# Weights on ScalarE's queue, no fill of BUF, and POOL's transfers issued singly: a graph network on Trainium2

## The chip, the cores and the metric

One core of one Trainium2 chip (trn2). The metric is the device time of one execution in microseconds, lower is better. Before: median 3374.11 of 3 runs (3371.04 to 3375.13).

## The reference

Four graph layers on 100,000 nodes with 128 features, 25,000 edges sorted by destination. After each layer: `x = layernorm(x + layer(x))`.

```python
# L0
u = segment_sum(h[src], dst);  h1 = relu(u @ W.T) + h;  out = layernorm(h1, gamma, beta)
# L1
z = h @ W;  e = leaky_relu(s_src[src] + s_dst[dst]);  alpha = softmax of e over each destination
out = segment_sum(alpha[:, None] * z[src], dst)
# L2
hn = layernorm(h, gamma, beta);  out = hn @ W_self + mean of hn[src] by dst @ W_neigh + b
# L3, on the first 50,000 nodes
msg = h[src] @ W_msg.T + b_msg + edge_embed[type];  messages = segment_sum(msg, dst)
out = gru_cell(messages, h);  zeros for the other nodes
```

A node that receives no edge needs no gather, so layers 0 to 2 of all nodes are computed straight through, and the receiving nodes again in slots.

## The kernel before, in words

Every engine has its own program, written out by hand; semaphores tie them together. The working memory is BUF (128 partitions x 145 x 128 floats), divided into rings.

**Set-up.** SP loads the index lists `dst`, `dst` shifted by one, and `src` in 9 DMAs (L321 to L334), then 19 DMAs of biases and weights (L336 to L348). VectorE waits for all 28 (L738), turns the lists into floats and masks (`idf`), PE transposes them, VectorE writes the per-partition indices `srci`, `sci`, `dgi` (`idx`, L745 to L748). Then the weights are transposed and combined (L751 to L772). The table of edge types `wcE` and the three rows of biases are each split into three bf16 parts (L773 to L780); SP moves the parts to their partitions (L354 to L358). When those nine DMAs have landed, VectorE fills BUF with zeros (L784, step `wcx`). SP's first request for x (L383), ScalarE and PE wait for that step.

**Phase AB** goes over the nodes in 98 steps of 1024 nodes (8 tiles), one step of each stage per engine step, with lags. In step g: SP loads x (`load`, L383), VectorE takes statistics (`bn1`, L796; L937), the arguments of three square roots are put together (`arguments`, L908 to L915), ScalarE takes the roots (`roots`, L1609), VectorE inverts them (`inverse`, L920) and makes the shifts (`shift`, L924; `shifts`, L929). ScalarE applies scale and shift (`xn`, L1603). POOL multiplies the result by gamma (`gamma`, L618, one 128x1024 operation). PE adds it to x and the bias (`y0`), VectorE takes its statistics (`bn2`, L796), ScalarE writes the normalized rows (`hn`, L1618), PE transposes them and multiplies by layer 2's weights, ScalarE copies between the two (`ev`, L1564), VectorE joins the terms (`third`, L957), takes statistics, and ScalarE normalizes (`x3`, L1626). SP stores two tables (L413, L389). ScalarE's order in step i is: hn of step i-4, xn of i-1, root of i, x3 of i-7, ev of i-4. VectorE's step begins with `inverse`, a bn stage, then `shift`.

POOL issues 600 indirect DMAs of 128 rows each beside AB: 200 gathers of source rows (L627), 200 puts of slot numbers (L637), 200 gets (L648). It waits for `idx` (L609), and issues them in groups of four after each multiply, so that one or two groups (four or eight transfers) follow a multiply:

```python
for k in range(ND):
    gamma(k)
    while fetches * ND < 3 * GS * (k + 1):
        ...
        fetches += 1
```

The later phases (layers 0 to 3 in slots, and the last layer's node phases) are not touched, except for one wait of PE ahead of the last one.

Of the kernel before, what the change touches and what calls it, by code (L numbers as in the profile page):

```python
# [7 lines left out]
BF16 = mybir.dt.bfloat16  # L8
ALU = mybir.AluOpType
# [4 lines left out]
P = 128  # L14
D = 128
# [4 lines left out]
TYPES = 9  # L20
CNT = TYPES + 1
R = 4
# [52 lines left out]
def unrolled(steps, stages):  # L75

    stages = [(o, body, (more + [0])[0]) for o, body, *more in stages]
    lag = max(o + more for o, _, more in stages)
    for i in range(steps + lag):
        for o, body, more in stages:  # L80
            if 0 <= i - o < steps + more:
                body(i - o, (i - o) % R)


def gnn_program(nc, x, src, dst, etype, w0, gamma0, beta0, w1, attn, gamma2, beta2, w_self, w_neigh, b2,
                w_msg, b_msg, embed, w_ih, w_hh, b_ih, b_hh, out):
    N, E = x.shape[0], src.shape[0]
    T = -(-E // (8 * P)) * 8
    HT = T // 2
# [15 lines left out]
    with ctx:  # L105
# [3 lines left out]
        def sem(name):  # L109
            return ctx.enter_context(nc.semaphore(name))  # L110
# [74 lines left out]
        def flat(t):  # L185
            return t.rearrange("p a b -> p (a b)")

        def c(k, n=1):
            return col[:, k:k + n]
# [8 lines left out]
        loaded, bounce, homes = sem("loaded"), sem("bounce"), sem("homes")  # L198
        pool_pass = sem("pool_pass")
        V = Steps(sem("dve_steps"),  # L200
                  "idf idx cen embc parts wcx one0 dots seqv ends cntr a0 a2 cnt b0 b2 exa d0 d2 take one1 rdeg")
# [34 lines left out]
        def finish(eng, name, but=()):  # L236

            q = ph[name]
            for k, n in q.end.items():
                if k in but or (isinstance(k, tuple) and k[0] in but):  # L240
                    continue
                eng.wait_ge(rg[k[0]][k[1]] if isinstance(k, tuple) else st[k], n)
# [30 lines left out]
        def raw(k, n=1):  # L273
            return BUF[:, k:k + n, :]
# [6 lines left out]
        wcE_f, wcE_g = flat(BUF[0:TYPES, 56:59, :]), flat(BUF[0:TYPES, 59:62, :])  # L281
        wcE_p = flat(BUF[0:TYPES, 62:67, :]).bitcast(BF16)[:, 0:9 * D].rearrange("p (k w) -> p k w", k=3)
# [36 lines left out]
        def _(sp):  # L319
# [3 lines left out]
            def ids(k, v, a0):  # L323

                n = E - a0
                full = n // D
                sp.dma_start(RI[0:HT, k, 0, :], v[a0:a0 + HT * D].rearrange("(p d) -> p d", d=D)).then_inc(loaded, 16)
                sp.dma_start(RI[0:full - HT, k, 1, :],
                             v[a0 + HT * D:a0 + full * D].rearrange("(p d) -> p d", d=D)).then_inc(loaded, 16)
                sp.dma_start(RI[full - HT:full - HT + 1, k, 1, 0:n - full * D],  # L330
                             v[a0 + full * D:E].rearrange("(p d) -> p d", p=1)).then_inc(loaded, 16)
# [3 lines left out]
            with nc.allow_non_contiguous_dma(reason="biases as columns"):  # L335
                for k, v in ((G2, gamma2), (B2, beta2), (BM, b_msg), (A1, attn[0:D]), (A2, attn[D:2 * D])):  # L336
                    sp.dma_start(c(k), v.rearrange("(p o) -> p o", o=1)).then_inc(loaded, 16)
                sp.dma_start(c(BIH, 3), b_ih.rearrange("(c p) -> p c", p=D)).then_inc(loaded, 16)
                sp.dma_start(c(BHH, 3), b_hh.rearrange("(c p) -> p c", p=D)).then_inc(loaded, 16)
            for k, w in ((R_W0, w0), (R_W1, w1), (R_WS, w_self), (R_WN, w_neigh), (R_WM, w_msg)):  # L340
                sp.dma_start(raw(k)[:, 0, :], w).then_inc(loaded, 16)
            sp.dma_start(w1s[:, :], w1).then_inc(loaded, 16)
            sp.dma_start(raw(R_WIH, 3), w_ih.rearrange("(c p) f -> p c f", p=D)).then_inc(loaded, 16)
            sp.dma_start(raw(R_WHH, 3), w_hh.rearrange("(c p) f -> p c f", p=D)).then_inc(loaded, 16)
            sp.dma_start(raw(R_EMB)[0:TYPES, 0, :], embed).then_inc(loaded, 16)
            sp.dma_start(bias_r[:, 0, :], beta0.rearrange("(o f) -> o f", o=1)).then_inc(loaded, 16)
            sp.dma_start(row[:, :], b2.rearrange("(o f) -> o f", o=1)).then_inc(loaded, 16)
            sp.dma_start(gam_b[:, :], gamma0.rearrange("(o f) -> o f", o=1).to_broadcast([P, D])).then_inc(loaded, 16)  # L348
# [3 lines left out]
            sp.wait_ge(bounce, 32)  # L352
            sp.wait_ge(*V.at("parts"))
            for k in range(3):  # L354
                sp.dma_start(bias3[k:k + 1, :, :], parts[:, k, :, :]).then_inc(bounce, 16)
                for h in range(2):
                    a = (2 * k + h) * TYPES
                    sp.dma_start(wcE6[a:a + TYPES, :], wcE_p[:, k, :]).then_inc(bounce, 16)  # L358
            sp.wait_ge(bounce, 176)

# [40 lines left out]
            sp.wait_ge(*V.at("wcx"))  # L401
            q = ph["AB"]
# [16 lines left out]
            unrolled(q.steps, [(0, load), (7, store12), (9, store3)])  # L419
# [92 lines left out]
            def moved(n):  # L512

                sp.wait_ge(bounce, 176 + 16 * n)
# [43 lines left out]
        def _(pool):  # L558
            g_ = nc.gpsimd

            def hold():

                pool.sem_inc(pool_pass, 1)
# [57 lines left out]
            def source_rows(g):  # L621
                r = g % R
                if q0.old(g):
                    pool.wait_ge(*q0.moved("gat", g - R, r))
                    hold()
                for t in range(4 * g, 4 * g + 4):
                    g_.indirect_dma_start(out=S[:, t, 0:D], out_offset=None, in_=x[:, :],  # L627
                                          in_offset=bass.IndirectOffsetOnAxis(ap=srci[:, t:t + 1], axis=0))\
                        .then_inc(rg["gat"][r], 16)

            def put_homes(g):
                r = g % R
                if qp.old(g):
                    pool.wait_ge(*qp.moved("put", g - R, r))
                    hold()
                for t in range(4 * g, 4 * g + 4):
                    g_.indirect_dma_start(out=home_d[:, :],  # L637
                                          out_offset=bass.IndirectOffsetOnAxis(ap=sci[:, t:t + 1], axis=0),
                                          in_=sid[:, t:t + 1], in_offset=None,
                                          bounds_check=N - 1, oob_is_err=False).then_inc(rg["put"][r], 16)  # L640

            def get_homes(g):
                r = g % R
                if qg.old(g):
                    pool.wait_ge(*qg.moved("get", g - R, r))
                    hold()
                for t in range(4 * g, 4 * g + 4):
                    g_.indirect_dma_start(out=homei[:, t:t + 1], out_offset=None, in_=home_d[:, :],  # L648
                                          in_offset=bass.IndirectOffsetOnAxis(ap=srci[:, t:t + 1], axis=0))\
                        .then_inc(rg["get"][r], 16)  # L650

            fetches = 0
            for k in range(ND):
                gamma(k)
                while fetches * ND < 3 * GS * (k + 1):
                    if fetches < GS:
                        source_rows(fetches)
                    elif fetches < 2 * GS:
                        put_homes(fetches - GS)
                    else:  # L660
                        if fetches == 2 * GS:
                            finish(pool, "HP")
                            hold()
                        get_homes(fetches - 2 * GS)
                    fetches += 1
# [49 lines left out]
        def _(dve):  # L715
# [9 lines left out]
            def do(ins):  # L725

                nonlocal cnt
                ins.then_inc(own, 1)
                cnt += 1
                dve.wait_ge(own, cnt)  # L730

            def step(ins, name, steps=V):

                steps.did(ins, name)
                dve.wait_ge(*steps.at(name))


            dve.wait_ge(loaded, 16 * 28)  # L738
# [10 lines left out]
            dve.wait_ge(*POOL.at("ident"))  # L749

# [21 lines left out]
            do(v.tensor_copy(wcE_f, PS[0:TYPES, 1, 0:3 * D]))  # L772
            for k in range(3):  # L773
                do(v.tensor_copy(wcE_p[:, k, :], wcE_f))
                do(v.tensor_copy(wcE_g, wcE_p[:, k, :]))
                do(v.tensor_tensor(wcE_f, wcE_f, wcE_g, ALU.subtract))
# [5 lines left out]
            dve.wait_ge(bounce, 176)  # L782

            step(v.memset(flat(BUF[:, :, :]), 0.0), "wcx")  # L784

# [164 lines left out]
            def third(g, r):  # L950
# [9 lines left out]
            unrolled(q.steps, [  # L960
                (1, inverse, LATE),
# [291 lines left out]
        def _(pe):  # L1253
# [27 lines left out]
            pe.wait_ge(*V.at("wcx"))  # L1281
            pe.wait_ge(bounce, 176)
# [239 lines left out]
            finish(pe, "G3")  # L1522
            gated("L3")
# [3 lines left out]
        def _(act):  # L1527
            s = nc.scalar
            act.wait_ge(*V.at("wcx"))
# [234 lines left out]
```

## Time and profile before

| | before |
|---|---|
| median of 3 runs | 3374.11 us (3371.04 to 3375.13) |
| the profiled execution, its own time | 3369.56 us |
| its span | 3367.8 us |
| busy over the span | PE 76%, VectorE 86%, ScalarE 75%, POOL 56% |
| first 77 us | PE 10.0 us busy, VectorE 33.0, ScalarE 0, POOL 3.1 |
| first transfer of POOL, first multiply | 92.38 us, 89.88 us |
| last multiply of AB | 1114.51 us |
| AB's last root | 1150.63 us |

"Busy" leaves out DMA issues, register and semaphore instructions. Times in the rows are microseconds from the start of the span unless marked ns. DVE is VectorE, ACT is ScalarE, PEld is PE's weight load, SPq is SP issuing a DMA. PEclk is the TensorE clock granted, as a share of full speed.

### The profile page before, as it was taken

What the parts mean: (1) busy time and instruction counts of PE and PEld (TensorE: products, weight loads), DVE (VectorE), ACT (ScalarE), POOL (GpSimd) and SP (SyncE); (2) the same over time, 40 slices, a digit from 0 to 9 for tenths busy, and PEclk for the clock granted to TensorE, in tenths of its full rate; (3) what the DMA queues carried; (4) which work ended last, traced back from release to release, by engine and by line L of the source; (5) the groups of instructions that cost most, each with busy time, mean ns of one, the idle gap of its engine ahead of it and who ended that gap; (6) DMA issues with size and microseconds to landing.
All of it is one profiled execution on the core that took longest, in us unless ns stands there. A gap on an engine that the chain in (4) does not pass through costs nothing. (4 is left out here: it accounts for less than half of the span.)

```text
span 3367.8 us, 50596 instructions
## 1 busy us (share of the span) xinstructions
PE 2571.0 (76%) x10375; PEld 1468.2 (44%) x10375; DVE 2911.7 (86%) x13068; ACT 2518.3 (75%) x6221; POOL 1887.6 (56%) x1727
## 2 busy tenths in 40 slices
PE   1688888888888677778850567885777888699995
PEld 0354444444444444334420554443666444344442
DVE  4899999999999799869997897998998799677775
ACT  0699999999999678778872346888999788645453
POOL 0777777777777667647762004774000677334445
PEclk7899998899989888889985778997888999899997
DMA  1365655554444434436632994665453455433331
GB/s 45 105 195 182 203 144 149 152 152 152 152 152 156 157 120 142 119 115 173 174 118 65 291 293 139 174 175 168 127 156 126 144 173 174 119 95 97 103 101 55
DMA packets 230394, 490.88 MB, mean 146 GB/s; under 512 B 54642, under 2 KB 113138, under 8 KB 230086
## 3 DMA queue, kind: packets, MB, share of 16 engines
q1 hardware_dynamic: 178886, 410.12, 38.0%
q0 software_dynamic: 51200, 77.54, 10.0%
q14 instruction: 222, 1.82, 0.2%
q8 instruction: 86, 1.41, 0.2%
HBM read 277.95 MB, written 211.32 MB: 145 GB/s over the span
## 5 line engine op out<-in xcount | busy, mean ns | idle before, releaser
L588 POOL DMA_INDIRECT S<-t,homei x600 | 633.4, 1056 | 775.1 <-issue 763.9
L1271 PE MATMUL PS<-BUF,whT 128*128 128x512 f32 x1476 | 694.3, 602 | 3.9 <-ACT BUF L1564 3.9
L1286 PE MATMUL PS<-ident,BUF 128*128 128x128 f32 x2952 | 424.8, 289 | 258.8 <-ACT BUF L1564 81.5
L796 DVE BATCH_NORM_STATS2 st<-BUF 128x6 f32<-128x128 f32 x2952 | 599.6, 274 | 7.9 <-DMA BUF<-in_x_dram 3.9
L1286 PEld LDWEIGHTS PS<-ident,BUF 128*128 128x128 f32 x2952 | 348.4, 149 | 430.3 <-issue 235.9
L1271 PE MATMUL PS<-BUF,ident 128*128 128x512 f32 x984 | 534.1, 669 | 0.0
L1675 ACT ACTIVATE BUF<-BUF,nm,rs 128x128 f32<-128x128 f32 x984 | 392.3, 479 | 50.4 <-DVE nm L997 50.1
L1271 PE MATMUL PS<-bias,ones 3*128 3x512 bf16 x492 | 206.9, 420 | 276.7 <-ACT BUF L1564 108.8
L1271 PE MATMUL PS<-wsc,BUF 128*128 128x128 f32 x1968 | 370.4, 328 | 0.0
L1271 PEld LDWEIGHTS PS<-BUF,whT 128*128 128x128 f32 x1476 | 260.2, 192 | 233.7 <-issue 227.7
L602 POOL DMA_INDIRECT out_dram<-BUF,sci x200 | 196.5, 982 | 264.8 <-ACT BUF L1675 139.6
L1271 PEld LDWEIGHTS PS<-wsc,BUF 128*128 128x128 f32 x1968 | 304.0, 226 | 65.2 <-issue 65.2
L1618 ACT ACTIVATE BUF<-PS,nmj,rsj 128x128 f32<-128x128 f32 x784 | 283.2, 472 | 52.4 <-DVE nmj L924 52.3
L1603 ACT ACTIVATE BUF<-BUF,nmj,rsj 128x128 f32<-128x128 f32 x784 | 314.4, 519 | 4.0 <-DVE nmj L929 4.0
L1626 ACT ACTIVATE BUF<-BUF,nmj,rsj 128x128 f32<-128x128 f32 x784 | 314.1, 513 | 0.0
L618 POOL TENSOR_TENSOR BUF<-BUF,gam_b 128x1024 f32<-128x1024 f32 x98 | 231.1, 2358 | 139.7 <-ACT BUF L1603 138.9
L796 DVE BATCH_NORM_STATS2 st<-PS 128x6 f32<-128x128 f32 x1384 | 288.2, 279 | 21.1 <-PE PS L1271 18.3
L1645 ACT ACTIVATE BUF<-BUF,col 128x1024 f32<-128x1024 f32 (+1 forms) x148 | 148.6, 1004 | 174.5 <-DVE BUF L1039 100.5
L1550 ACT ACTIVATE BUF<-PS,nm,rs 128x128 f32<-128x128 f32 x600 | 217.4, 483 | 77.2 <-DVE nm L818 77.2
L1271 PEld LDWEIGHTS PS<-bias,ones 3*128 3x128 bf16 x492 | 45.3, 92 | 514.8 <-issue 306.9
L1271 PEld LDWEIGHTS PS<-BUF,ident 128*128 128x128 f32 x984 | 180.6, 204 | 198.0 <-issue 198.0
L684 POOL DMA_INDIRECT BUF<-in_x_dram,dgi x200 | 211.3, 1057 | 87.5 <-issue 59.1
(226 smaller groups left out, 4868.6 us busy)
## 6 DMA issues: line engine op xcount, KB each, us to landing
t<-BUF SPq DMA_DIRECT2D x147, 520.0 KB
BUF<-t SPq DMA_DIRECT2D x147, 512.0 KB, 4.2
t<-BUF SPq DMA_DIRECT2D x122, 512.0 KB
BUF<-in_x_dram SPq DMA_DIRECT2D x97, 512.0 KB, 4.3
out_dram<-BUF SPq DMA_DIRECT2D x97, 512.0 KB
BUF<-keep_d SPq DMA_DIRECT2D x50, 512.0 KB, 5.7
BUF<-same_d SPq DMA_DIRECT2D x25, 512.0 KB, 5.9
BUF<-take_d SPq DMA_DIRECT2D x25, 512.0 KB, 4.7
```

The lines of the kernel that those rows point to most:

```text
L588: g_.indirect_dma_start(out=S[:, t, 0:width], out_offset=None, in_=table[:, :], in_offset=bass.IndirectOffsetOnAxis(ap=index[:, t:t + 1], ...
L602: g_.indirect_dma_start(out=table[:, :], out_offset=bass.IndirectOffsetOnAxis(ap=sci[:, g * n + j:g * n + j + 1], axis=0), in_=rows(r)[:, ...
L618: g_.tensor_tensor(row, row, gam_b[:, :].unsqueeze(1).to_broadcast([P, W, D]), ALU.mult)\
L684: g_.indirect_dma_start(out=ring(X_, r)[:, j, :], out_offset=None, in_=x[:, :], in_offset=bass.IndirectOffsetOnAxis(ap=dgi[:, t:t + 1], ax ...
L796: ins = v.bn_stats(stats[:, j, :], src_[:, j, :])
L1271: return te.matmul(o, a, b, start=start, stop=stop)
L1286: ins = te.transpose(o[:, j, :], source[:, j, :], ident[:, :])
L1550: ins = s.activation((rows or (lambda r: ring(O_, r, n)))(r)[:, j, :], source(r)[:, j, :], ACT.Identity, bias=nm2[:, r, j:j + 1], scale=rs ...
L1603: ins = s.activation(xn_ring(r)[:, j, :], ring(X_, r)[:, j, :], ACT.Identity, bias=nmj[:, r, 0, j:j + 1], scale=rsj[:, r, 0, j:j + 1])
L1618: ins = s.activation(wrow(r)[:, j, :], wide(2 * (r % 2))[:, j, :], ACT.Identity, bias=nmj[:, k, 1, j:j + 1], scale=rsj[:, k, 4, j:j + 1])
L1626: ins = s.activation(ring(A3_, r)[:, j, :], ring(A3_, r)[:, j, :], ACT.Identity, bias=nmj[:, k, 2, j:j + 1], scale=rsj[:, k, 2, j:j + 1])
L1675: ins = s.activation(Y(r)[:, j, :], Y(r)[:, j, :], ACT.Identity, bias=nm2[:, r, j:j + 1], scale=rs2[:, r, j:j + 1])
```

## The change

- SP loads the 9 lists only; ScalarE issues the 19 loads of biases and weights at its start. VectorE waits for the lists (semaphore `listed`), and for the weights (`loaded`) after the indices.
- The zero fill of BUF is gone. Step `wcx` is now the copy of the type table; SP asks for x after it, and the splits of the biases follow.
- The type table's split moves into AB (VectorE, step 2), its six DMAs into AB on SP (step 8), its buffers into `gring`.
- The three bias DMAs stand on SP after the second load of x; PE and ScalarE wait for `parts`.
- POOL issues its transfers one by one: 32 of the 600 ahead of the first multiply, and the other 568 spread over the 98 steps.

```diff
-            for k in range(3):
-                sp.dma_start(bias3[k:k + 1, :, :], parts[:, k, :, :]).then_inc(bounce, 16)
-                for h in range(2):
-                    a = (2 * k + h) * TYPES
-                    sp.dma_start(wcE6[a:a + TYPES, :], wcE_p[:, k, :]).then_inc(bounce, 16)
-            sp.wait_ge(bounce, 176)
...
             sp.wait_ge(*V.at("wcx"))
+            sp.wait_ge(bounce, 32)
...
-            unrolled(q.steps, [(0, load), (7, store12), (9, store3)])
+            def send_biases(g, r):
+                sp.wait_ge(*V.at("parts"))
+                for k in range(3):
+                    sp.dma_start(bias3[k:k + 1, :, :], parts[:, k, :, :]).then_inc(bounce, 16)
+            def send_types(g, r):
+                sp.wait_ge(*V.at("split"))
+                for k in range(3):
+                    for h in range(2):
+                        a = (2 * k + h) * TYPES
+                        sp.dma_start(wcE6[a:a + TYPES, :], wcE_p[:, k, :]).then_inc(types, 16)
+            unrolled(q.steps, [(0, load), (1, send_biases, 1 - ND), (8, send_types, 1 - ND), (7, store12), (9, store3)])
+            sp.wait_ge(bounce, 80)
...
-            fetches = 0
+            first = 32
+            for n in range(first):
+                fetch(n)
             for k in range(ND):
                 gamma(k)
-                while fetches * ND < 3 * GS * (k + 1):
...
+                for n in range(first + (3 * T - first) * k // ND, first + (3 * T - first) * (k + 1) // ND):
+                    fetch(n)
...
-            dve.wait_ge(loaded, 16 * 28)
+            dve.wait_ge(listed, 16 * 9)
...
             dve.wait_ge(*POOL.at("ident"))
+            dve.wait_ge(loaded, 16 * 19)
...
-            do(v.tensor_copy(wcE_f, PS[0:TYPES, 1, 0:3 * D]))
-            for k in range(3):
-                do(v.tensor_copy(wcE_p[:, k, :], wcE_f))
-                do(v.tensor_copy(wcE_g, wcE_p[:, k, :]))
-                do(v.tensor_tensor(wcE_f, wcE_f, wcE_g, ALU.subtract))
+            dve.wait_ge(homes, 16)
+            step(v.tensor_copy(wcE_f, PS[0:TYPES, 1, 0:3 * D]), "wcx")
...
-            dve.wait_ge(bounce, 176)
-
-            step(v.memset(flat(BUF[:, :, :]), 0.0), "wcx")
...
             unrolled(q.steps, [
+                (2, split_types, 1 - ND),
                 (1, inverse, LATE),
...
-            pe.wait_ge(*V.at("wcx"))
-            pe.wait_ge(bounce, 176)
+            pe.wait_ge(*V.at("parts"))
+            pe.wait_ge(bounce, 80)
...
             finish(pe, "G3")
+            pe.wait_ge(types, 96)
             gated("L3")
...
-            act.wait_ge(*V.at("wcx"))
+                for k, v in ((G2, gamma2), (B2, beta2), (BM, b_msg), (A1, attn[0:D]), (A2, attn[D:2 * D])):
+                    act.dma_start(c(k), v.rearrange("(p o) -> p o", o=1)).then_inc(loaded, 16)
...
+            act.wait_ge(*V.at("parts"))
```

`fetch(n)` is transfer n of the 600: for every fourth it waits, as before, until the group four groups back has landed; ahead of transfer 400 it waits for all puts. `split_types` holds the nine operations that L773 to L776 were.

## Rows read from the trace of the kernel before

**Rows 1.** Windows, one stretch of AB: busy us (instructions) of each engine, PEclk, DMA share, GB/s

```profile
171.84:1091.22 919.38, 787.39 (x3134) 440.20 (x3133) 884.21 (x5482) 878.96 (x2264) 718.47 (x620) 0.92 0.53 162
```

**Rows 2.** Timeline of the start: start us, duration us, engine, line, operation, out<-in

```profile
9.10 0.29 SPq L330 DMA_DIRECT2D BUF<-in_src_dram  x1
...
17.67 0.36 SPq L348 DMA_DIRECT2D gam_b<-in_L_gnn_gamma_dram  x1
21.02 0.56 DVE L739 CAST BUF<-BUF 100x768 f32<-100x768 int32 x1 [21.02 <-DMA gam_b<-in_L_gnn_gamma_dram]
...
26.18 0.37 DVE L748 TENSOR_SCALAR dgi<-PS 128x200 int32<-128x200 f32 x1
...
40.74 0.55 DVE L772 COPY BUF<-PS 9x384 f32<-9x384 f32 x1
...
49.44 0.17 DVE L781 MEMSET ones<- 3x128 bf16 x1
...
52.59 1.46 SPq L358 DMA_DIRECT2D wcE<-BUF  x2
...
61.27 15.53 DVE L784 MEMSET BUF<- 128x18560 f32 x1 [11.67 <-issue]
76.87 22.52 SPq L383 DMA_DIRECT2D BUF<-in_x_dram  x5
80.69 1.65 DVE L796 BATCH_NORM_STATS2 st<-BUF 128x6 f32<-128x128 f32 x8 [3.89 <-DMA BUF<-in_x_dram]
```

**Rows 3.** Timeline of POOL and ScalarE: multiplies 0, 7 and 8, roots 9, 12 and 96

```profile
89.88 2.34 POOL L618 TENSOR_TENSOR BUF<-BUF,gam_b 128x1024 f32<-128x1024 f32 x1 [86.01 <-ACT BUF L1603]
...
162.13 2.36 POOL L618 TENSOR_TENSOR BUF<-BUF,gam_b 128x1024 f32<-128x1024 f32 x1 [1.31 <-ACT BUF L1603]
...
174.36 2.36 POOL L618 TENSOR_TENSOR BUF<-BUF,gam_b 128x1024 f32<-128x1024 f32 x1
...
171.84 0.38 ACT L1609 ACTIVATE sdj<-arg,zeroc 128x40 f32<-128x40 f32 x1
...
203.40 0.34 ACT L1609 ACTIVATE sdj<-arg,zeroc 128x40 f32<-128x40 f32 x1
...
1091.22 0.36 ACT L1609 ACTIVATE sdj<-arg,zeroc 128x40 f32<-128x40 f32 x1
```

**Rows 4.** Timeline of two steps of AB: ScalarE, then POOL, then VectorE's shift

```profile
499.71 0.33 ACT L1609 ACTIVATE sdj<-arg,zeroc 128x40 f32<-128x40 f32 x1
...
509.74 0.34 ACT L1609 ACTIVATE sdj<-arg,zeroc 128x40 f32<-128x40 f32 x1
...
514.94 2.90 ACT L1618 ACTIVATE BUF<-PS,nmj,rsj 128x128 f32<-128x128 f32 x8 [0.88 <-DVE nmj L924]
...
520.76 0.34 ACT L1609 ACTIVATE sdj<-arg,zeroc 128x40 f32<-128x40 f32 x1
...
499.94 2.35 POOL L618 TENSOR_TENSOR BUF<-BUF,gam_b 128x1024 f32<-128x1024 f32 x1 [1.15 <-ACT BUF L1603]
...
512.50 2.37 POOL L618 TENSOR_TENSOR BUF<-BUF,gam_b 128x1024 f32<-128x1024 f32 x1
...
503.61 0.15 DVE L924 SCALAR_TENSOR_TENSOR nmj<-mvj,rsj 128x8 f32<-128x8 f32 x1
...
513.43 1.47 DVE L924 SCALAR_TENSOR_TENSOR nmj<-mvj,rsj 128x8 f32<-128x8 f32 x1
```

**Rows 5.** Single lines (ns min/median/max), the first 30 us' DMA queue, SP's longest wait

```profile
L627 POOL DMA_INDIRECT S<-in_x_dram,srci x200: 940/944/1146, 92.4 to 430.4; - x100
...
L924 DVE SCALAR_TENSOR_TENSOR nmj<-mvj,rsj x104: 144/184/2923, 86.1 to 1151.4; 128x8 f32<-128x8 f32 x104
...
q1 hardware_dynamic: 4328, 1.67, 24.2%
...
SPq L365 <- PE PS L1271: 833.2, 93, 14.2
```

**Rows 6.** Timeline of layer 0's slots: a transfer of POOL beside VectorE's multiply (L882)

```profile
1204.95 2.01 POOL L684 DMA_INDIRECT BUF<-in_x_dram,dgi  x1 [0.30 <-issue]
```

More of the change, by code:

```diff
@@ L197, in gnn_program @@
         rg = {k: [sem(f"{k}{r}") for r in range(R)] for k in "ldx ldm lda ldc sto st2 gat own put get sct".split()}
-        loaded, bounce, homes = sem("loaded"), sem("bounce"), sem("homes")
+        loaded, listed, bounce, homes, types = sem("loaded"), sem("listed"), sem("bounce"), sem("homes"), sem("types")
         pool_pass = sem("pool_pass")
         V = Steps(sem("dve_steps"),
-                  "idf idx cen embc parts wcx one0 dots seqv ends cntr a0 a2 cnt b0 b2 exa d0 d2 take one1 rdeg")
+                  "idf idx cen embc wcx parts split one0 dots seqv ends cntr a0 a2 cnt b0 b2 exa d0 d2 take one1 rdeg")
         PEQ = Steps(sem("pe_steps"), "ids emb wcx rows cnt0 cntc a0 a2 b0 b2 d0 d2 rdeg")
@@ L280, in gnn_program @@
         parts = flat(BUF[0:1, 44:49, :]).bitcast(BF16)[:, 0:9 * D].rearrange("p (k w d) -> p k w d", k=3, w=3)
-        wcE_f, wcE_g = flat(BUF[0:TYPES, 56:59, :]), flat(BUF[0:TYPES, 59:62, :])
-        wcE_p = flat(BUF[0:TYPES, 62:67, :]).bitcast(BF16)[:, 0:9 * D].rearrange("p (k w) -> p k w", k=3)
+        stage = gring[0:TYPES, :, :, :].rearrange("p a b d -> p (a b d)")
+        wcE_f, wcE_g = stage[:, 0:3 * D], stage[:, 3 * D:6 * D]
+        wcE_p = stage[:, 6 * D:11 * D].bitcast(BF16)[:, 0:9 * D].rearrange("p (k w) -> p k w", k=3)
         part_f = BUF[0:1, 49:52, :]
@@ L326, in ids @@
                 full = n // D
-                sp.dma_start(RI[0:HT, k, 0, :], v[a0:a0 + HT * D].rearrange("(p d) -> p d", d=D)).then_inc(loaded, 16)
+                sp.dma_start(RI[0:HT, k, 0, :], v[a0:a0 + HT * D].rearrange("(p d) -> p d", d=D)).then_inc(listed, 16)
                 sp.dma_start(RI[0:full - HT, k, 1, :],
-                             v[a0 + HT * D:a0 + full * D].rearrange("(p d) -> p d", d=D)).then_inc(loaded, 16)
+                             v[a0 + HT * D:a0 + full * D].rearrange("(p d) -> p d", d=D)).then_inc(listed, 16)
                 sp.dma_start(RI[full - HT:full - HT + 1, k, 1, 0:n - full * D],
-                             v[a0 + full * D:E].rearrange("(p d) -> p d", p=1)).then_inc(loaded, 16)
+                             v[a0 + full * D:E].rearrange("(p d) -> p d", p=1)).then_inc(listed, 16)
             ids(0, dst, 0)
@@ L334, in _ @@
             ids(2, src, 0)
[L335 to L348, printed above, removed]
             sp.wait_ge(*V.at("idf"))
@@ L351, in _ @@
             sp.dma_start(same_d[0:1].rearrange("(p o) -> p o", o=1), zeroc[0:1, :]).then_inc(bounce, 16)
-            sp.wait_ge(bounce, 32)
-            sp.wait_ge(*V.at("parts"))
-            for k in range(3):
-                sp.dma_start(bias3[k:k + 1, :, :], parts[:, k, :, :]).then_inc(bounce, 16)
-                for h in range(2):
-                    a = (2 * k + h) * TYPES
-                    sp.dma_start(wcE6[a:a + TYPES, :], wcE_p[:, k, :]).then_inc(bounce, 16)
-            sp.wait_ge(bounce, 176)
             sp_pass = sem("sp_pass")
@@ L512, in moved @@
             def moved(n):
-                sp.wait_ge(bounce, 176 + 16 * n)
+                sp.wait_ge(bounce, 80 + 16 * n)
             def send(dest, source):
@@ L619, in gamma, with fetch @@
                     .then_inc(st["gm"], 1)
[L621 to L624, printed above, removed]
+            def fetch(n):
+                kind, t = n // T, n % T
+                g, r = t // 4, t // 4 % R
+                q, name = ((q0, "gat"), (qp, "put"), (qg, "get"))[kind]
+                if n == 2 * T:
+                    finish(pool, "HP")
                     hold()
-                for t in range(4 * g, 4 * g + 4):
+                if t % 4 == 0 and q.old(g):
+                    pool.wait_ge(*q.moved(name, g - R, r))
+                    hold()
+                if kind == 0:
                     g_.indirect_dma_start(out=S[:, t, 0:D], out_offset=None, in_=x[:, :],
@@ L629, in source_rows @@
                         .then_inc(rg["gat"][r], 16)
[L631 to L636, printed above, removed]
+                elif kind == 1:
                     g_.indirect_dma_start(out=home_d[:, :],
@@ L640, in put_homes @@
                                           bounds_check=N - 1, oob_is_err=False).then_inc(rg["put"][r], 16)
[L642 to L647, printed above, removed]
+                else:
                     g_.indirect_dma_start(out=homei[:, t:t + 1], out_offset=None, in_=home_d[:, :],
@@ L650, in get_homes @@
                         .then_inc(rg["get"][r], 16)
-            fetches = 0
+            first = 32
+            for n in range(first):
+                fetch(n)
             for k in range(ND):
                 gamma(k)
-                while fetches * ND < 3 * GS * (k + 1):
[L656 to L665, printed above, removed]
+                for n in range(first + (3 * T - first) * k // ND, first + (3 * T - first) * (k + 1) // ND):
+                    fetch(n)
             finish(pool, "HG")
@@ L781, in _, with split_types @@
             step(v.memset(ones3[:, :], 1.0), "parts")
-            dve.wait_ge(bounce, 176)
-            step(v.memset(flat(BUF[:, :, :]), 0.0), "wcx")
+            def split_types(g, r):
+                for k in range(3):
+                    do(v.tensor_copy(wcE_p[:, k, :], wcE_f))
+                    do(v.tensor_copy(wcE_g, wcE_p[:, k, :]))
+                    ins = v.tensor_tensor(wcE_f, wcE_f, wcE_g, ALU.subtract)
+                    if k < 2:
+                        do(ins)
+                step(ins, "split")
             def bn_stage(q, name, stats, source, *needs):
@@ L1528, in _ @@
             s = nc.scalar
-            act.wait_ge(*V.at("wcx"))
+            with nc.allow_non_contiguous_dma(reason="biases as columns"):
+                for k, v in ((G2, gamma2), (B2, beta2), (BM, b_msg), (A1, attn[0:D]), (A2, attn[D:2 * D])):
+                    act.dma_start(c(k), v.rearrange("(p o) -> p o", o=1)).then_inc(loaded, 16)
+                act.dma_start(c(BIH, 3), b_ih.rearrange("(c p) -> p c", p=D)).then_inc(loaded, 16)
+                act.dma_start(c(BHH, 3), b_hh.rearrange("(c p) -> p c", p=D)).then_inc(loaded, 16)
+            for k, w in ((R_W0, w0), (R_W1, w1), (R_WS, w_self), (R_WN, w_neigh), (R_WM, w_msg)):
+                act.dma_start(raw(k)[:, 0, :], w).then_inc(loaded, 16)
+            act.dma_start(w1s[:, :], w1).then_inc(loaded, 16)
+            act.dma_start(raw(R_WIH, 3), w_ih.rearrange("(c p) f -> p c f", p=D)).then_inc(loaded, 16)
+            act.dma_start(raw(R_WHH, 3), w_hh.rearrange("(c p) f -> p c f", p=D)).then_inc(loaded, 16)
+            act.dma_start(raw(R_EMB)[0:TYPES, 0, :], embed).then_inc(loaded, 16)
+            act.dma_start(bias_r[:, 0, :], beta0.rearrange("(o f) -> o f", o=1)).then_inc(loaded, 16)
+            act.dma_start(row[:, :], b2.rearrange("(o f) -> o f", o=1)).then_inc(loaded, 16)
+            act.dma_start(gam_b[:, :], gamma0.rearrange("(o f) -> o f", o=1).to_broadcast([P, D])).then_inc(loaded, 16)
+            act.wait_ge(*V.at("parts"))
             def root(q, name, after, out_, source):
```

## The prediction, written before the changed kernel ran

> **What bounds the kernel now.** I read the page's busy table first: no engine is full over the span, so a mean decides nothing. The diff touches only the start and phase AB, so I cut the time there. The first 77 us are a serial chain with most engines idle. In a long stretch inside AB [rows 1] VectorE and ScalarE are both about 96% busy, POOL 78%, PE 86%.
>
> The start, in order of time [rows 2]: SP issues 9 loads of the lists, then 19 of weights; VectorE begins only when the last has landed (21.02); the indices are done at 26.55; the type table's copy follows at 40.74, the last split ends at 49.6, the DMAs of the split parts keep VectorE waiting to 61.27, the fill of BUF takes 15.53, SP asks for x at 76.87, and the first statistics start at 80.69.
>
> The AB loop [rows 3, 4]: I took each step from one `roots` activation (L1609) to the next. From root 9 (171.84) to root 96 (1091.22) there are 87 steps of 10.57 us on average. They are of two kinds. In a clean one (499.71 to 509.74) ScalarE never waits: 10.03 us, its own work. In the next it waits 0.88 us for `shift` (L924), which VectorE took 1.47 us over instead of 0.15, and the step is 11.02. The reason stands on POOL: its multiply by gamma (L618) ran from 512.50 to 514.87, over the time of L924, and L924 ended with it. It started late because POOL had eight transfers after its previous multiply; after four it is early and waits for ScalarE. Of the 87 steps, 41 are clean; the other 46 average 11.05. So **AB is bound by ScalarE at about 10.01 us, plus a collision with POOL's multiply in every other step.**
>
> **The change part by part.**
>
> *Lists first.* SP's last list load is issued at 9.10 in the trace of before; the last of all took 3.35 us from issue to VectorE's start (17.67 to 21.02) [rows 2]. The same 3.35 gives 12.45. ScalarE's 19 loads now run beside them; all 28 and the first stores keep the 16 DMA engines busy 24.2% of the first 30 us, 7.3 us of work [rows 5], so I take 13.0 (bounds 12.4 and 16). The gain is 8.0. The 19 issues cost ScalarE what they cost SP, 8.6 us (from 9.39, the end of the last list's issue, to 18.03), ending near 10; it is idle then. The wait for them (19 loads) comes after the indices, at 18.5, and adds nothing.
>
> The Trainium skill, DMA: Bandwidth & Descriptors, "Issuing engines are not separate DMA queues", says that loads from two engines interleave on the same DMA engines, and that a second issuer saves issue time only. Were the lists held up by the weights to the upper bound, the sum would be 84.
>
> *No fill, early request.* The type table's copy would end at 41.29 less 8.0, 33.3; SP asks for x there, VectorE starts statistics 3.8 later, at 37.1, just as the bias splits end (4.3 us after the copy). Multiply 0 would be ready 9.2 later (80.69 to 89.88 [rows 2, 3]), at 46.3, against 89.88 before: 43.5 us. What is left of the old wait: three bias DMAs, about 2 us on SP, after its second load. Loads 2 and 3 go out near 39 and are wanted from 48.
>
> *32 transfers early.* They stand ahead of multiply 0 on POOL. They can start when the indices are there: 13.0 + 5.5 = 18.5. One transfer costs 1.25 us (0.94 [rows 5] and 0.30 of issue ahead of it [rows 6]), so 32 end at 58.7 — 12 us later than multiply 0 was ready. **So the start is now set by POOL, not by the fill.** VectorE's casts and two-input operations of the set-up now run beside POOL's transfers. Nearest row: a transfer beside a multiply of VectorE took 2.01 instead of 0.94 [rows 6]. Bounds 0 and 9 us (all such VectorE work between the indices and the last split); I take 2, nearer zero, since hundreds of transfers beside VectorE in AB kept their 0.94 [rows 5]. Multiply 0: 60.7, which is 29.2 ahead.
>
> The Trainium skill, SBUF — State Buffer, "Who interferes with whom", says that VectorE's copies and casts from SBUF to SBUF can keep POOL off a shared port pair, which it needs to write descriptors, for the whole instruction. Were that to apply in full here, the sum would be 80.
>
> *One by one.* After multiply k POOL now issues 5 or 6 transfers (568 over 98 steps: 78 sixes) instead of 4 or 8. POOL's own step is 2.25 + 1.25 n: 12.23 measured for eight (162.13 to 174.36 [rows 3]). For puts it is 2.25 + 1.29 n (12.56 for eight: 499.94 to 512.50) [rows 4]. Six gathers: 9.75; six puts: 9.98; five: 8.5 and 8.7. All are under ScalarE's 10.01, so in the steady state multiply k always starts when ScalarE's rows are ready, ends 2.4 later, and L924 (3.7 after, at 503.61 against 499.94) finds it gone. Each step is clean.
>
> In the ramp, POOL still sets the pace. Multiply 8 falls at 60.7 + 8×2.25 + 46×1.25 = 136.2, against 174.36 before [rows 3]: 38 ahead. POOL gains 0.5 us a step on ScalarE, so they meet about step 12, with one collision of some 2 us on the way. I put root 12 at 163, against 203.40 [rows 3]: **40 us ahead** (bounds 33 and 44).
>
> From root 12 to root 96 before: 84 steps in 887.8. Clean: 84 × 10.01 = 840.8. **47 us more.** Bounds: 20 (over half of the collisions stay) and 50.
>
> *Costed at nothing.* Type splits on VectorE (nine operations, 4.0 us) come in step 2, while VectorE waits for PE's first result, which waits for multiply 0; uncovered: 4 us. Six DMAs of the type table on SP (0.73 each, 4.4 [rows 2]) stand ahead of store 1 and load 9; SP waited 833 us on PE in AB [rows 5]; uncovered: 4.4. PE waits for `types` ahead of the last phase only, and VectorE for `homes` at 33, a store issued before the lists. POOL has six transfers left after its last multiply instead of four, 2.5 us; there it waited longer for PE.
>
> **Sum:** 40 + 47 = 87. The profiled execution took 3369.56 (span 3367.8): 3282.6. The runs' median, 3374.11, lies 4.55 above it, so I predict 3287. Later phases shift whole. A measurement tells about 0.2% (7 us) from no change.
>
> **Rivals.**
>
> 1. *Only the start pays* (0.20). PE takes over: it works 787 of the 919 us at a granted clock of 0.92 [rows 1], 9.05 us of a step, leaving 1 us in a clean one. Or POOL's multiplies stay late and collide as now. Against: PE idles most before ScalarE's copy in clean steps. Gain 40 + 0 to 20: 3314 to 3334.
> 2. *Slower: a lasting collision* (0.03). Six puts leave 0.03 us of slack. If the multiply settles over L924 in every step, steps are like the five in the window in which L924 took 2.2 to 2.9 us (its longest, 2.92 [rows 5]), 12.0 to 12.6 long. Slower begins at a mean of 11.05 (10.57 + 40/84); at 12.3 the loss is 84 × 1.73 − 40 = +105: 3479. Against: a long step lets POOL catch up, which is why these five stand alone.
> 3. *The early transfers cost what they save* (0.05): transfers in the set-up take 2 us each, multiply 0 is at 84, the start gives some 15, and the fewer later ones 47: 3312. For it: the 2.01 row. Against: few transfers of AB are stretched at all [rows 5], and most of the set-up's VectorE operations are shorter than that multiply.
>
> The forecast has 0.72, with its own range 3276 to 3305. For 8 in 10 the range goes down to 3272 (44 + 50, and 8 for parts that I left at nothing) and up to 3325, into rival 1. Faster 0.95, same 0.02, slower 0.03.
>
> **What the next profile would show.** VectorE's first cast near 13; first transfer near 18.7; multiply 0 near 60; no BUF memset. L924 at 0.15 us in nearly all steps after 12; ScalarE's wait for it gone from 40 us; roots 10.0 apart. Wrong if roots stay above 10.3 apart, if PE ends ScalarE's or VectorE's waits in AB, or if multiply 0 stands where its rows are ready (46).

## The result, and the profile after

The changed kernel took 3287.32 us (median of 4 runs, 3284.07 to 3289.57), the kernel before 3372.57 in the same comparison (4 runs): ratio 0.9746, 95% interval 0.9729 to 0.9763. The profiled execution took 3287.87, its span is 3286.1, 81.7 us less than before. So the profile explains 81.7, not the 87 of the sum; the medians lie 85.3 apart.

The start of the changed kernel, from the timeline (start us, duration us, engine, line, operation), beside [rows 2] and the first row of [rows 3]:

```profile
8.47 0.35 SPq L331 DMA_DIRECT2D BUF<-in_src_dram  x1
...
11.03 0.36 ACTq L1525 DMA_DIRECT2D gam_b<-in_L_gnn_gamma_dram  x1
15.01 0.56 DVE L717 CAST BUF<-BUF 100x768 f32<-100x768 int32 x1 [15.01 <-DMA BUF<-in_src_dram]
...
20.82 1.12 POOL L624 DMA_INDIRECT S<-in_x_dram,srci  x1 [16.96 <-DVE dgi L726]
...
35.52 0.84 SPq L361 DMA_DIRECT2D BUF<-in_x_dram  x2
...
37.38 1.08 POOL L624 DMA_INDIRECT S<-in_x_dram,srci  x1 [0.30 <-issue]
...
39.88 1.64 DVE L777 BATCH_NORM_STATS2 st<-BUF 128x6 f32<-128x128 f32 x8
...
45.75 3.18 ACT L1600 ACTIVATE BUF<-BUF,nmj,rsj 128x128 f32<-128x128 f32 x8 [0.76 <-DVE nmj L910]
...
61.43 2.35 POOL L610 TENSOR_TENSOR BUF<-BUF,gam_b 128x1024 f32<-128x1024 f32 x1
```

ScalarE's rows for multiply 0 are ready at 48.9 (45.75 + 3.18); the multiply begins at 61.43, with no wait in brackets, straight behind a transfer. The 32 transfers fill POOL from 20.82 to 61.4. SP asks for x at 35.52 instead of 76.87.

The loop, ScalarE's and POOL's groups from root 12 (163.58) to root 96 (1011.32): busy us, mean ns, then idle us before them and what ended it. The same ScalarE groups in the kernel before, root 12 to root 96, are in the second fence.

```profile
L1600 ACT ACTIVATE BUF<-BUF,nmj,rsj 128x128 f32<-128x128 f32 x673 | 289.3, 744 | 0.0
L1615 ACT ACTIVATE BUF<-PS,nmj,rsj 128x128 f32<-128x128 f32 x672 | 260.0, 691 | 0.0
L1606 ACT ACTIVATE sdj<-arg,zeroc 128x40 f32<-128x40 f32 x85 | 46.7, 550 | 4.2 <-DVE arg L896 4.2
...
L610 POOL TENSOR_TENSOR BUF<-BUF,gam_b 128x1024 f32<-128x1024 f32 x84 | 197.6, 2352 | 37.9 <-ACT BUF L1600 35.4
```

```profile
L1618 ACT ACTIVATE BUF<-PS,nmj,rsj 128x128 f32<-128x128 f32 x672 | 242.8, 472 | 39.1 <-DVE nmj L924 39.1
```

The 39.1 us that ScalarE waited for `shift` are gone, and POOL now waits for ScalarE before 56 of its 84 multiplies. 80 of the 84 steps are under 10.3 us, against 40 before; the mean is 10.09 instead of 10.57. One step is 14.7 long (root 69 to root 70), and the timeline shows how it came about:

```profile
691.45 0.97 POOL L628 DMA_INDIRECT home_d<-sid,sci  x1 [0.30 <-issue]
698.03 0.98 POOL L633 DMA_INDIRECT homei<-home_d,srci  x1 [5.61 <-issue]
...
700.29 2.38 POOL L610 TENSOR_TENSOR BUF<-BUF,gam_b 128x1024 f32<-128x1024 f32 x1
...
738.72 3.05 DVE L910 SCALAR_TENSOR_TENSOR nmj<-mvj,rsj 128x16 f32<-128x16 f32 x1
739.38 2.35 POOL L610 TENSOR_TENSOR BUF<-BUF,gam_b 128x1024 f32<-128x1024 f32 x1
...
747.28 3.00 DVE L896 SCALAR_TENSOR_TENSOR arg<-arg,mvj 128x8 f32<-128x8 f32 x1
747.90 2.35 POOL L610 TENSOR_TENSOR BUF<-BUF,gam_b 128x1024 f32<-128x1024 f32 x1
750.31 0.33 ACT L1606 ACTIVATE sdj<-arg,zeroc 128x40 f32<-128x40 f32 x1 [4.19 <-DVE arg L896]
```

Ahead of the first get, the program makes POOL wait for all puts, 5.6 us. Multiply 64 is then 4.7 us late; POOL recovers a quarter us a step, and on the way back two multiplies land on VectorE's `shifts` (3.05 instead of 0.16) and `arguments` (3.00 instead of 0.17). The second makes ScalarE wait. In the kernel before, a multiply stood between the last put and the first get, and the idle time behind it was 0.94 us:

```profile
777.52 0.98 POOL L637 DMA_INDIRECT home_d<-sid,sci  x1 [0.30 <-DMA home_d<-sid,sci]
778.51 2.37 POOL L618 TENSOR_TENSOR BUF<-BUF,gam_b 128x1024 f32<-128x1024 f32 x1
781.82 1.00 POOL L648 DMA_INDIRECT homei<-home_d,srci  x1 [0.94 <-issue]
```

From AB's last root to the end it is 2216.0 us against 2217.1: the later phases only shifted.

### The profile page after: what moved, and what is told of

The parts are those of the page before. It is cut to its first block and busy times, and to the rows that moved or that the text cites. A ratio compares the mean times of both kernels' runs of the same rounds, so it can differ in the third digit from the quotient of the medians.

```text
span 3286.1 us, 50595 instructions
## 1 busy us (share of the span) xinstructions
PE 2544.2 (77%) x10375; PEld 1460.2 (44%) x10375; DVE 2839.1 (86%) x13067; ACT 2512.6 (76%) x6221; POOL 1883.0 (57%) x1727
## 5 line engine op out<-in xcount | busy, mean ns | idle before, releaser
L1253 PE MATMUL PS<-BUF,ident 128*128 128x512 f32 x984 | 518.4, 652 | 0.0
L1253 PE MATMUL PS<-wsc,BUF 128*128 128x128 f32 x1968 | 363.2, 323 | 0.0
L1600 ACT ACTIVATE BUF<-BUF,nmj,rsj 128x128 f32<-128x128 f32 x784 | 334.0, 715 | 5.8 <-DVE nmj L910 5.8
L1623 ACT ACTIVATE BUF<-BUF,nmj,rsj 128x128 f32<-128x128 f32 x784 | 331.7, 693 | 0.0
L1253 PEld LDWEIGHTS PS<-wsc,BUF 128*128 128x128 f32 x1968 | 297.4, 222 | 64.0 <-issue 64.0
L1615 ACT ACTIVATE BUF<-PS,nmj,rsj 128x128 f32<-128x128 f32 x784 | 301.0, 665 | 7.7 <-DVE nmj L905 7.7
L1561 ACT ACTIVATE BUF<-PS 128x1024 f32<-128x1024 f32 (+1 forms) x271 | 274.0, 1011 | 5.0 <-PE PS L1268 4.2
L1547 ACT ACTIVATE BUF<-PS,nm,rs 128x128 f32<-128x128 f32 x600 | 217.7, 487 | 77.2 <-DVE nm L799 77.2
```

The source lines that it names most:

```text
L1253: return te.matmul(o, a, b, start=start, stop=stop)
L1547: ins = s.activation((rows or (lambda r: ring(O_, r, n)))(r)[:, j, :], source(r)[:, j, :], ACT.Identity, bias=nm2[:, r, j:j + 1], scale=rs ...
L1561: s.activation(dest(r), source, ACT.Copy).then_inc(st[name], 1)
L1600: ins = s.activation(xn_ring(r)[:, j, :], ring(X_, r)[:, j, :], ACT.Identity, bias=nmj[:, r, 0, j:j + 1], scale=rsj[:, r, 0, j:j + 1])
L1615: ins = s.activation(wrow(r)[:, j, :], wide(2 * (r % 2))[:, j, :], ACT.Identity, bias=nmj[:, k, 1, j:j + 1], scale=rsj[:, k, 4, j:j + 1])
L1623: ins = s.activation(ring(A3_, r)[:, j, :], ring(A3_, r)[:, j, :], ACT.Identity, bias=nmj[:, k, 2, j:j + 1], scale=rsj[:, k, 2, j:j + 1])
```

## The experiments

Each ratio is to the kernel before on the same chip; e1 to e4, e5 to e8 and e9 to e12 ran on one chip each. Across chips the ratios are compared; the kernel before differs by up to 10 us between them. e5_after_again is the changed kernel once more. "Multiply 0" and "root 12" are starts in the profile, "mean step" is root 12 to root 96 over 84.

| | ratio, 95% interval | multiply 0 | root 12 | mean step |
|---|---|---|---|---|
| before | 1 | 89.88 | 203.40 | 10.57 |
| changed | 0.9746, 0.9729 to 0.9763 | 61.43 | 163.58 | 10.09 |
| e5_after_again | 0.9750, 0.9733 to 0.9766 | 61.35 | 165.97 | 10.06 |
| e1_groups | 0.9860, 0.9844 to 0.9877 | 61.24 | 172.62 | 10.41 |
| e2_groups_pieces | 0.9820, 0.9804 to 0.9836 | 61.29 | 170.85 | 10.26 |
| e3_fill | 0.9812, 0.9795 to 0.9828 | 75.96 | 179.72 | 10.06 |
| e4_weights_sp | 0.9756, 0.9740 to 0.9773 | 59.52 | 161.69 | 10.06 |
| e6_first20 | 0.9720, 0.9703 to 0.9737 | 49.08 | 151.64 | 10.07 |
| e7_puts_first | 0.9754, 0.9737 to 0.9770 | 64.06 | 168.00 | 10.04 |
| e8_both | 0.9715, 0.9698 to 0.9731 | 48.50 | 151.79 | 10.06 |
| e9_before_single | 0.9857, 0.9841 to 0.9874 | 88.93 | 191.36 | 10.12 |
| e10_groups_first0 | 0.9881, 0.9865 to 0.9898 | 48.76 | 162.60 | 10.57 |
| e11_first0 | 0.9732, 0.9716 to 0.9748 | 48.91 | 151.84 | 10.14 |
| e12_first20_sp | 0.9709, 0.9693 to 0.9725 | 48.87 | 151.42 | 10.07 |

**e1_groups**: groups of four again.

```diff
+            sent = first
             for k in range(ND):
                 gamma(k)
-                for n in range(first + (3 * T - first) * k // ND, first + (3 * T - first) * (k + 1) // ND):
-                    fetch(n)
+                while (sent - first) * ND < (3 * T - first) * (k + 1):
+                    for n in range(sent, sent + 4):
+                        fetch(n)
+                    sent += 4
```

> The changed kernel with one part undone: after the 32 early transfers POOL again issues in groups of four (142 groups over 98 steps, so 45% of the multiplies are followed by eight). Theory (a multiply that starts late lies over VectorE's shift, and the shift stands still until it ends): about 45% of the steps from root 12 to root 96 are 11.0 long, the mean is 10.4 to 10.55, ScalarE waits about 30 to 40 us for the shift, and the time is 3315 to 3328. Rival (it was enough that 568 instead of 600 transfers stand in the loop): the mean stays at 10.1 and the time at 3287.

The mean step went to 10.41, and 38 steps have a `shift` of over 0.5 us; ScalarE waits 26.7 us for it, from root 12 to root 96 (expected 30 to 40):

```profile
L1618 ACT ACTIVATE BUF<-PS,nmj,rsj 128x128 f32<-128x128 f32 x672 | 242.9, 475 | 26.7 <-DVE nmj L908 26.7
```

The grain, not the number of transfers in the loop, brings the collisions back.

**e2_groups_pieces**: e1_groups, and the multiply as four instructions.

```diff
-                g_.tensor_tensor(row, row, gam_b[:, :].unsqueeze(1).to_broadcast([P, W, D]), ALU.mult)\
-                    .then_inc(st["gm"], 1)
+                for a in range(0, W, 2):
+                    ins = g_.tensor_tensor(row[:, a:a + 2, :], row[:, a:a + 2, :],
+                                           gam_b[:, :].unsqueeze(1).to_broadcast([P, 2, D]), ALU.mult)
+                ins.then_inc(st["gm"], 1)
```

> Like e1_groups, but the multiply by gamma is four instructions of 256 columns instead of one of 1024. Theory (VectorE's two-input instruction waits for one whole instruction of POOL): the shift waits 0.6 us at most, ScalarE's wait for it falls below 10 us, the mean step is 10.05 to 10.2 although POOL has as many late multiplies or more, time 3285 to 3300. Rival (it is the lateness of the multiplied rows that costs, not a lock): mean and time as in e1_groups or worse, 3315 to 3335.

One late multiply of it, in the timeline:

```profile
244.82 2.77 POOL L611 TENSOR_TENSOR BUF<-BUF,gam_b 128x256 f32<-128x256 f32 x4
...
245.84 0.48 DVE L910 SCALAR_TENSOR_TENSOR nmj<-mvj,rsj 128x8 f32<-128x8 f32 x1
246.24 0.77 DVE L915 SCALAR_TENSOR_TENSOR nmj<-mvj,rsj 128x16 f32<-128x16 f32 x1
246.38 2.89 ACT L1620 ACTIVATE BUF<-PS,nmj,rsj 128x128 f32<-128x128 f32 x8
```

The multiply is as late as in e1_groups, but `shift` waits for one piece only, and ScalarE starts at once. Its wait for `shift` fell from 26.7 to 0.7 us: VectorE waits for an instruction of POOL, not for the multiplied rows. The whole gain is smaller than expected (10.26, not 10.05 to 10.2): `shifts`, next in line, waits for another piece (over 0.5 us in 39 of the 84 steps), and ScalarE now waits 9.4 us for the arguments. VectorE was busy 9.86 us of a step here, some 0.2 less than ScalarE's 10.04; that it falls behind for want of this slack is argued, not shown.

**e3_fill**: the three bias DMAs, then the fill, and only then SP's request for x; PE and ScalarE wait for the fill too. The lines below are VectorE's part.

```diff
             step(v.memset(ones3[:, :], 1.0), "parts")
+            dve.wait_ge(bounce, 80)
+            step(v.memset(flat(BUF[:, :, :]), 0.0), "wcx")
```

> The changed kernel with the zero fill of BUF back: the three bias DMAs, then the fill, and only then SP's request for x. Theory (the start is set by POOL's 32 early transfers, the fill was covered for 12 to 15 us): statistics 0 near 64 instead of 39.9, multiply 0 near 73.5 instead of 61.4, and the time 5 to 12 us over the changed kernel's, 3292 to 3299. Rival (fill and wait were paid in full): 24 us over, 3311.

Multiply 0 came at 75.96, 14.5 later than in the changed kernel, not the 27 by which root 0 is later (71.50 against 44.66): the 32 transfers did cover half. The total is 0.0066 of the time over the changed kernel's ratio, 22 us with an uncertainty of some 8; the profile shows 15 to the end of AB. That is more than my 5 to 12. I had counted on a ramp (the steps up to root 12, in which POOL sets the pace) that shortens once POOL is ahead, but from multiply 0 to multiply 8 it took 77.2 us against 75.6.

**e4_weights_sp**: ScalarE's 19 loads moved back to SP, behind `ids(2, src, 0)`.

> The changed kernel with the 19 loads of weights and biases back on SP's queue, behind the lists; the separate waits stay. Theory (the start follows the lists, the indices and POOL's 32 transfers; the weights have slack): without ScalarE's loads beside them the lists land 1 to 3 us earlier than 15.0, multiply 0 comes 1 to 3 us earlier than 61.4, and the time is 3284 to 3287: ScalarE's queue gives nothing. Rival (the second queue saves its 8 us of issue): multiply 0 near 68, time 3293 to 3296.

```profile
9.20 0.29 SPq L331 DMA_DIRECT2D BUF<-in_src_dram  x1
...
13.08 0.56 DVE L731 CAST BUF<-BUF 100x768 f32<-100x768 int32 x1 [13.08 <-DMA BUF<-in_src_dram]
...
21.14 0.23 DVE L744 TENSOR_SCALAR cen<-ident 128x128 f32<-128x128 f32 x1 [2.53 <-DMA gam_b<-in_L_gnn_gamma_dram]
...
35.40 0.84 SPq L375 DMA_DIRECT2D BUF<-in_x_dram  x2
```

Without ScalarE's loads beside them the lists are there at 13.08 instead of 15.01, the weights cost a wait of 2.53 later, and SP asks for x at 35.40 instead of 35.52. The total is the changed kernel's within the error. So ScalarE's queue gives nothing measurable. VectorE's start at 13.08, against 21.02 in the kernel before, comes with the weights still on SP's queue: it is the separate wait for the lists that gives it.

**e6_first20**, **e7_puts_first**, **e8_both** (`first = 20`; the first two kinds of transfer exchanged; both).

> The changed kernel with 20 early transfers instead of 32, 580 in the loop. Theory (the start is set by POOL, which stands in front of multiply 0 for 12 transfers longer than the rows need): multiply 0 near 46.5 to 47, 15 us earlier; root 12 12 to 15 earlier, near 150; steps behind it as in the changed kernel (5.92 transfers each, still under ScalarE's 10.0); 11 to 15 us less than e5_after_again. Rival (POOL has to issue the 12 transfers anyway and is as full as ScalarE, so they come back in the loop): the mean step rises by 0.1 or more and 0 to 5 us are left.

> The changed kernel with the 200 puts ahead of the 200 gathers, so that the puts have long landed when the first get asks for them. Theory (POOL's 5.6 us wait at the change made multiply 64 4.7 us late, and the late multiplies lay over VectorE's shifts and arguments 5 steps later): no step over 12 us, 84 steps of 10.03 to 10.06, 3 to 6 us less than e5_after_again. Rival (the long step has another cause, or comes back elsewhere): the mean stays at 10.09.

> 20 early transfers and puts first. If both hold and add: multiply 0 near 47, mean step 10.03 to 10.06, 15 to 20 us less than e5_after_again. If the fuller loop (5.92 transfers, first third puts of 1.28 us) leaves too little room, collisions come back in the first 33 steps and less than 10 us are gained.

With 20 early transfers the multiply waits for ScalarE and starts 12 us sooner (15 were expected), and the mean step stays at 10.07, so the loop has room for the rest:

```profile
49.08 2.34 POOL L610 TENSOR_TENSOR BUF<-BUF,gam_b 128x1024 f32<-128x1024 f32 x1 [2.45 <-ACT BUF L1600]
```

3272.38 against 3283.43 for the changed kernel on the same chip, 11 us. Puts first was a miss: no wait at the change and a mean of 10.04, but puts are slower to issue (1.28 us), the ramp ends 2 us later, and the reference profile (e5_after_again) lost only 2.0 us at the change, not 4.7. It gains nothing (3284.56). Both together: 3271.17, no better than 20 alone.

e6_first20 also shows that the wait at the change has no fixed price. It is longer there than in the changed kernel:

```profile
696.61 0.99 POOL L633 DMA_INDIRECT homei<-home_d,srci  x1 [6.03 <-issue]
```

Yet the next multiply, at 701.39, falls behind `shift` (698.74), and the longest step near it (root 66 to root 67) is 10.48. The cost is 4.7 us in the changed kernel, 2.0 in its second profile and 0.5 here: it depends on what the late multiplies land on.

**e9_before_single**, **e10_groups_first0**, **e11_first0**: the loop's part alone on the kernel before; the start's part alone (groups of four, none early); both, none early.

> The kernel before with one part of the change alone: POOL's 600 transfers one by one over the 98 steps (6 or 7 after each multiply), none early, everything else as before. Theory (grain alone removes the collisions): multiply 0 stays at 89.9, the mean step from root 12 to root 96 falls from 10.57 to 10.05 to 10.15, and the time is 33 to 44 us under before (ratio 0.987 to 0.990). Rival (the 32 early transfers make the room that the loop needs; with 6.12 transfers a step POOL's put steps of up to 11.2 us are over ScalarE's 10.0, so it is late again): mean 10.3 or more, at most 22 us gained.

> The changed kernel's start with POOL's old pattern: no early transfers, groups of four. Theory (the start's parts are worth 43 us by themselves, and the early transfers cost part of it): multiply 0 near 46.5, mean step 10.57 as before, time 40 to 46 us under before (ratio 0.986 to 0.988). Rival (the loop is bound so that a sooner start is lost in a longer loop): less than 30 us.

> The changed kernel with no early transfer, all 600 one by one in the loop. Theory: multiply 0 near 46.5; mean step 10.05 to 10.2, since 6.12 transfers still fit for gathers and gets and are level with ScalarE for puts; 6 to 14 us under the changed kernel (ratio 0.971 to 0.973). Rival (without early transfers POOL becomes the bound): mean 10.3 or more, time at or over the changed kernel's.

The parts add: 1 - 0.9857 and 1 - 0.9881 make 0.0262, and together they give 0.0268. By the ratios the start alone is worth 40 us (38 between the medians, expected 40 to 46), the grain alone 48 (expected 33 to 44). Of these, 37.8 lie between root 12 and root 96, as the theory has it; 12.0 lie ahead of root 12, which the expectation left out. Rows of e9_before_single show a late multiply that costs nothing:

```profile
207.47 2.37 POOL L618 TENSOR_TENSOR BUF<-BUF,gam_b 128x1024 f32<-128x1024 f32 x1
...
201.37 0.38 ACT L1595 ACTIVATE sdj<-arg,zeroc 128x40 f32<-128x40 f32 x1
...
211.38 0.41 ACT L1595 ACTIVATE sdj<-arg,zeroc 128x40 f32<-128x40 f32 x1
...
204.86 0.15 DVE L910 SCALAR_TENSOR_TENSOR nmj<-mvj,rsj 128x8 f32<-128x8 f32 x1
```

The multiply is 6.1 us behind the root here, far later than in the collided steps of [rows 4] (2.8), and the step is 10.01: it falls behind `shift` and ahead of the next arguments. e11_first0 is as good as the changed kernel within the intervals: 32 early transfers add nothing. Of 0, 20 and 32, 20 gave the lowest time, but its interval overlaps that of 0 (0.9720 and 0.9732), and no number between was run.

**e12_first20_sp**: 20 early transfers, weights on SP.

> 20 early transfers, and the weights back on SP's queue. Theory (lists land 2 us sooner without ScalarE's loads, the rows of step 0 do not): multiply 0 near 48, time within 3 us of the version with 20 early transfers (ratio 0.971 to 0.973). Rival (with POOL out of the way the weights' queue now sets the start): 4 to 8 us more than it.

Ratio 0.9709, the lowest of all and equal to e6_first20 and e8_both within the intervals. By the ratios all three are 9 to 14 us under the changed kernel.

## Why the prediction came out, point by point

- **ScalarE bounds AB, plus a collision with POOL's multiply**: shown. Grain alone nearly removes it (e9: 2.9 us of ScalarE's wait for `shift` left of 39.1), grain back restores it (e1: 26.7), cutting the instruction shortens `shift`'s wait to a piece (e2), and a multiply that is later still does no harm (e9).
- **Lists at 13.0**: 15.01, within the bounds. From the last list's issue to VectorE's first cast it is 6.5 us with ScalarE's loads beside them, and 3.9 in e4, where the weights follow behind. The trace agrees with the Trainium skill, DMA: Bandwidth & Descriptors, "Issuing engines are not separate DMA queues", by which loads of two issuing engines interleave on the same DMA engines. Multiply 0's rows came late with the lists: ready at 48.9, not 46.3.
- **Start set by POOL's 32 transfers, multiply 0 at 60.7**: 61.43; that POOL's transfers set it is shown by e6. The first transfer came 2.3 us later than summed (20.82, not 18.5), while the allowance of 2 us for VectorE's work beside them was 0.6: six transfers beside the casts and subtractions of the splits took 1.04 to 1.10 instead of 0.94. The two errors cancelled but for 0.7. That it came so near is luck. (18.5 and 32 times 1.25 make 58.5; the prediction's 58.7 counts from 18.7.) The Trainium skill, SBUF — State Buffer, "Who interferes with whom", says that a copy or cast of VectorE can block POOL fully for its whole instruction. In the trace no transfer was stretched by more than 0.16 us, less than half of one cast (0.35), and the loss stayed far under the upper bound of 9 us. Whether a cast holds POOL off for the rest of its own length cannot be told from these rows.
- **Root 12 at 163, 40 us ahead**: 163.58, 39.8 ahead. The ramp's collision on `shift` was there (1.54 us, the step ahead of root 12), and one on `arguments` (2.25 at 79.84), where POOL set the pace. In the second profile (e5) root 12 is at 165.97, with a `shift` of 2.94 in the ramp.
- **47 us behind it**: the term that was mis-sized. It was 40.1 in the profile after (887.8 less 847.7), 43.2 in e5. Of the missing 6.9, 4.7 is the step of 14.7 us. The prediction does not name the change from puts to gets at all, and so puts it at nothing; its rows do not show that place. One by one, the last puts stand right ahead of the first get, and the program makes it wait for them: 5.61 us, against 0.94 in the kernel before. The rest, some 2 to 3 us, is ScalarE's rate: with no pause it makes a step in 10.04 on average, not 10.01; most starts are 10.01 apart, and every 15 to 20 steps one is 0.3 to 0.5 longer.
- **87 in all**: 81.7 in the profile, 85.3 between the medians. That 3287 met 3287.32 is partly luck: the sum was 5.3 too large against the two profiled executions, and it was taken from a median 4.55 above the profiled one.
- **Costed at nothing**: the type splits and the six DMAs on SP did stay covered. The splits ran from 48.81 to 52.81, and step 1's rows were ready at 56.75, while POOL reached multiply 1 at 69.92 only. The six DMAs took SP 4.56 us from 106.64 on, and up to root 12 no DMA ended a wait of VectorE or ScalarE.
- **The rivals** did not occur: from root 12 to root 96 PE worked 741 of 848 us at a granted clock of 0.94, ended none of ScalarE's waits and 6.3 us of VectorE's, and no lasting collision came.

## What to carry to other kernels

Where a short instruction of one engine stands still until a long one of another ends, look for the phase at which the long one starts: spreading the other work of its engine evenly kept it off the short one, and gave 48 us here by itself. Before work is put early into an idle engine, ask when the first thing behind it is wanted: 20 early transfers fit, and 32 cost 11 us more. A start that loses its longest step (a fill) is set by the next one, so the gain is the distance to that, not the length of the step: putting the fill back cost 15 us to the end of AB in the profile, though it and its wait delay root 0 by 27.

## What the runs showed of the hardware

Not `shift` alone stood still beside POOL's multiply: so did `shifts` (3.05 us), `arguments` (3.00) and, in the ramp, a plain `tensor_scalar` of 24 columns (2.84 in the kernel before), in each case until POOL's multiply had ended. These three records began 0.45 to 0.66 us before the multiply did, while POOL's last transfer was still running. Statistics (0.27 to 0.28 us each) and the operations with one input from PSUM (`third`, 0.34) ran beside the multiply at their usual length. ScalarE's records lengthen when it never pauses: the root takes 0.34 us at 163.58 and 0.70 at 544.81, with most starts 10.01 apart and results 10.03 to 10.04 apart, until a step that is 0.3 to 0.5 longer sets it back. What limits the results to that rate was not tested.

```profile
544.81 0.70 ACT L1606 ACTIVATE sdj<-arg,zeroc 128x40 f32<-128x40 f32 x1
...
554.82 0.72 ACT L1606 ACTIVATE sdj<-arg,zeroc 128x40 f32<-128x40 f32 x1
```
